# A fused attention and expert kernel: routing in groups of 4, 2 and 1 slots, the tile table planned beside the last placing, first table rows loaded earlier

## The chip, the cores and the metric

The kernel runs on one core of one Trainium2 chip. The metric is the device time of one execution in microseconds. Three runs of the kernel before gave 1291.06, 1292.98 and 1293.13 us; the median is 1292.98 us.

## The reference

64 images of 84 x 84 are cut into patches of 16 x 16 (25 each) and projected to 256 features; with 77 text rows this makes 102 tokens per image, 6528 in all. Then two blocks with residuals follow.

```python
h = concat(patches(x) @ W, txt)                     # 64 x 102 x 256
# attention: q, k of the normalised rows, l2-normed by head; 16 heads of 16
resonance = sigmoid((q @ k.T - 0.29514) * 15)
h = h + ((resonance * (q @ gq) * (k @ gk)) @ v) @ Wo + bo
# experts: 8 of them, the two best of each token, C = 2*2*6528/8 rows in each
logits = layernorm(h) @ Wg
idx1, idx2 = best two experts;  w1, w2 = their gates, normed to sum 1
pos1 = cumsum(mask1) - mask1                         # place in the expert's list
pos2 = cumsum(mask2) - mask2 + sum(mask1)
h = h + sum over both choices of w * (gelu(x @ W1[e] + b1[e]) @ W2[e] + b2[e])
```

Every token needs a place in its expert's list, and the places are counted over all tokens in order. No expert tile can start before the last token has its place.

## The kernel before, in words

The program has three blocks, and all engines leave one before the next begins. `prepare_and_tokenise` loads and splits the weights. `fusion_attention` works through 32 slots of two images each. `expert_tiles` works through 59 tiles of the expert lists, 50 of 256 rows and 9 of 128.

**The attention's pipeline.** `fusion_attention` is written out slot by slot, in a loop over s from 0 to TOTAL - 1 = 41, without a loop on the chip. In step s the engines work on different slots: loading and the first norm for s, the projections for s - 2, scores and collapse for s - 3, the output product for s - 4 (it gives `h2`), and the second norm, `x2` and the logits for s - 5. Each engine has its queue of instructions in that order; semaphores tie them together. The last slot's logits (slot 31) are copied in step 36 (line 1063).

**Routing.** Slots are routed in groups of 4. For the group that starts at slot 4g the kernel chooses the experts in step 4g + 9 (`route`, lines 880 to 894, on VectorE), counts ranks on TensorE in step 4g + 10 (`ranks`, line 600: 16 small products for 8 images), reads them (`read_ranks`, lines 899 and 900), and in the same step places the tokens (`place`, lines 911 to 932, on VectorE). `place` ends in `entry` and `slot_i`: what is written to the table in memory, and where. GpSimd then writes them with indirect DMAs (`scatter`, line 850), four per slot, so 16 per group. The last group of four is chosen in step 37 and placed in step 38; steps 39 to 41 hold only the rest of its scatters. The chains of dependent VectorE instructions of one step (the inverse square root of lines 134 to 138, `route`, `place`) are issued in turn by `in_turn`: each link waits only for its own last link.

**The normalised rows.** `keep_x2` (line 786, ScalarE) writes `x2`, SyncE stores it to `xln` (line 566), TensorE turns it. There is one buffer `x2`, so `keep_x2` of a slot waits until the store of the slot before has landed.

**The tile table.** After step 41's code VectorE runs `plan_tiles` (lines 387 to 444): from the counts per expert it works out, for each of 59 tiles, the expert, the first table row and the rows left. Every instruction waits for the one before it. Its scratch space lies in `qn` and `qk_sq`. GpSimd ends the block with a wait for all 128 scatters.

**The expert block's start.** GpSimd clears `b2_rows` (line 1158). SyncE then loads the bias rows (line 1143), reads a tile's first row into a register (line 1128) and loads the tile's table rows into `tab` (line 1151), two tiles ahead. VectorE makes row numbers of them (lines 1274 to 1276), GpSimd gathers the rows of `xln` (line 1173, one instruction per 128 rows; it first waits for the bias rows), TensorE turns them (line 1196) and runs both products (lines 1224 and 1211).

Of the kernel before, what the change touches and what calls it, by code (L numbers as in the profile page):

```python
# [20 lines left out]
F32 = mybir.dt.float32  # L21
BF16 = mybir.dt.bfloat16
I32 = mybir.dt.int32
# [25 lines left out]
GB = GROUP * PAIR  # L49
BIAS_PARTS = 3  # L50
# [316 lines left out]
def plan_tiles(nc, m, st, small, large):  # L367
# [10 lines left out]
    first, second, count, halves, full, begin, end, v_start, v_left, rest = [room(E) for _ in range(10)]  # L378
    whole_i = room(E).bitcast(I32)
    before = room(E * E).rearrange("p (a b) -> p a b", a=E)  # L380
    any_, expert, start, left, rows = [room(TILES) for _ in range(5)]
    own, other = [large[:, i * TILES * E:(i + 1) * TILES * E].rearrange("p (t e) -> p t e", e=E) for i in range(2)]
    n1, n2 = m.placed[:, 0:E], m.placed[:, E:2 * E]

    def share(x, shift):

        st.do(v.tensor_scalar(whole_i, x, float((1 << shift) - 1), None, ALU.add) if shift == HALF_BITS else v.tensor_copy(whole_i, x))
        st.do(v.tensor_scalar(whole_i, whole_i, shift, None, ALU.arith_shift_right))

    def queue(counts):  # L390

        st.do(v.tensor_tensor(before, m.below.rearrange("p (a b) -> p a b", a=E), counts.unsqueeze(1).to_broadcast([P, E, E]), ALU.mult))
        st.do(v.tensor_reduce(begin, before, AX.X, ALU.add))
        st.do(v.tensor_tensor(end, begin, counts, ALU.add))

    def assign(tiles, size):
# [4 lines left out]
        mine, work = own[:, tiles], other[:, tiles]  # L401
        st.do(v.tensor_tensor(mine, t_of, over(begin), ALU.is_ge))
        st.do(v.tensor_tensor(work, t_of, over(end), ALU.is_ge))
        st.do(v.tensor_tensor(mine, mine, work, ALU.subtract))
        st.do(v.scalar_tensor_tensor(out=v_start, in0=begin, scalar=float(-size), in1=v_start, op0=ALU.mult, op1=ALU.add))
        st.do(v.scalar_tensor_tensor(out=v_left, in0=begin, scalar=float(size), in1=v_left, op0=ALU.mult, op1=ALU.add))
        st.do(v.tensor_reduce(any_[:, tiles], mine, AX.X, ALU.add))
        for value, out in ((m.index_e, expert), (v_start, start), (v_left, left)):
            st.do(v.tensor_tensor(work, mine, over(value), ALU.mult))
            st.do(v.tensor_reduce(out[:, tiles], work, AX.X, ALU.add))  # L410
        st.do(v.tensor_tensor(rows[:, tiles], m.tile_no[:, 0:n], any_[:, tiles], ALU.mult))
        st.do(v.tensor_scalar(rows[:, tiles], rows[:, tiles], float(size), None, ALU.mult))

    HALF_BITS = P.bit_length() - 1
    st.do(v.tensor_scalar(first, n1, float(CAP), None, ALU.min))
    st.do(v.tensor_scalar(second, n1, -1.0, float(CAP), ALU.mult, ALU.add))
    st.do(v.tensor_tensor(second, second, n2, ALU.min))
    st.do(v.tensor_scalar(second, second, 0.0, None, ALU.max))
    st.do(v.tensor_tensor(count, first, second, ALU.add))
    share(count, HALF_BITS)  # L420
    st.do(v.tensor_copy(halves, whole_i))
    share(halves, 1)
    st.do(v.tensor_copy(full, whole_i))
    queue(full)
    st.do(v.tensor_scalar(begin, begin, float(FULL), None, ALU.min))
    st.do(v.tensor_scalar(end, end, float(FULL), None, ALU.min))
    st.do(v.tensor_tensor(full, end, begin, ALU.subtract))
    st.do(v.tensor_tensor(v_start, m.centre_e, first, ALU.subtract))
    st.do(v.tensor_copy(v_left, count))
    assign(slice(0, FULL), TILE)  # L430
    st.do(v.scalar_tensor_tensor(out=halves, in0=full, scalar=-2.0, in1=halves, op0=ALU.mult, op1=ALU.add))
    queue(halves)
    st.do(v.tensor_scalar(rest, full, float(TILE), None, ALU.mult))
    st.do(v.tensor_tensor(v_start, m.centre_e, first, ALU.subtract))
    st.do(v.tensor_tensor(v_start, v_start, rest, ALU.add))
    st.do(v.tensor_tensor(v_left, count, rest, ALU.subtract))
    assign(slice(FULL, TILES), P)
    st.do(v.tensor_tensor(start, start, rows, ALU.add))
    st.do(v.tensor_tensor(left, left, rows, ALU.subtract))

    for h in range(PARTS):
        st.do(v.tensor_tensor(m.valid[:, :, h], left, m.pos_p[:, h:h + 1].to_broadcast([P, TILES]), ALU.is_gt))
    st.do(v.tensor_copy(m.tile_info[:, 0, :], expert))
    st.do(v.tensor_copy(m.tile_info[:, 1, :], start))


def fusion_attention(nc, m, dram):
# [5 lines left out]
    PROJ, ATT, OUT, ROUTE, PLACE = 2, 3, 4, 5, 10  # L453
    TOTAL = SLOTS + PLACE
    RING = GROUP
    CHOOSE_AT, PLACE_AT = (PLACE - 1) % RING, PLACE % RING
    with ExitStack() as ctx:
# [12 lines left out]
        qk_sq = sb("qk_sq", [P, PAIR, 2 * D], F32)  # L470
        x1T = sb("x1T", [P, 2, PAIR, 2, KC, N], BF16)
# [26 lines left out]
        slot_f = sb("slot_f", [P, GB, 2], F32)  # L498
# [11 lines left out]
        rank_ps, count_ps = bQK1[:, 0:GB * W], bQK1[:, GB * W:(GB + 1) * W]  # L510
# [4 lines left out]
            lg_read masks_ready pos_done pos_read entry_ready scattered w_hi_ready w_lo_ready dve_steps2  # L515
            pad_zero bias_set ex_ready sg_ready h_again_loaded""".split()
        q = {n: sem(n) for n in names}
        h_loaded = [sem(f"h_loaded{i}") for i in range(2)]
# [8 lines left out]
        def run(eng, slot):  # L527
            for s in range(TOTAL):
                slot(s, s % RING, known(s))

# [13 lines left out]
        def _(sp):  # L544
# [7 lines left out]
            def slot(s, k, ok):  # L552
# [11 lines left out]
                if ok(OUT + 1, SLOTS):  # L564
                    sp.wait_ge(q["x2_ready"], o)
                    sp.dma_start(rows_of(dram["xln"], o - 1), x2[0:N]).then_inc(q["xln_stored"], 16)
# [7 lines left out]
            sp.wait_ge(q["xln_stored"], 16 * SLOTS)  # L574

        @block.tensor
        def _(pe):
# [18 lines left out]
            def ranks():  # L596


                mk = masks[0:N].rearrange("n b c e -> n (b c e)")
                add = lambda out, lhs, rhs, first, last: nc.tensor.matmul(out, lhs, rhs, start=first, stop=last, skip_group_check=True)  # L600
                add(rank_ps, m.tri[0:N, :], mk, True, False)
                for back in range(1, GB):
                    add(rank_ps[:, back * W:], m.ones[0:N, :], mk[:, 0:(GB - back) * W], False, back == GB - 1)
                for b in range(GB):
                    mm = add(count_ps, m.ones[0:N, :], mk[:, b * W:(b + 1) * W], b == 0, b == GB - 1)
# [810 lines left out]
```

## Time and profile before

| | |
|---|---|
| median of three runs | 1292.98 us |
| profiled execution, its own time | 1294.25 us |
| its span, first to last instruction | 1292.4 us |
| TensorE busy | 1175.0 us (91%) |
| TensorE weight loads busy | 987.0 us (76%) |
| VectorE busy | 847.6 us (66%) |
| ScalarE busy | 581.5 us (45%) |
| GpSimd busy | 444.5 us (34%) |
| mean granted TensorE clock | 0.953 |

The table is an average over the three blocks. The profile also shows the span in 40 slices of 32.3 us: TensorE is at 9 tenths or more in nearly all of them, but at 1 tenth in slices 19 and 20 (some 580 to 646 us), between the attention and the experts, where the slices' granted clock is 0.5.

### The profile page before, as it was taken

Reading aid. Unit: us, or ns where it says so; the run is one execution under the profiler, and the core shown is the slowest. Engines: PE = TensorE matmul, PEld = TensorE weight load, DVE = VectorE, ACT = ScalarE, POOL = GpSimd, SP = SyncE. Lnnn points to the kernel's source line nnn. Section 1 sums busy time; section 2 is a strip of 40 time slices with the busy share of each in tenths; the row PEclk is TensorE's granted clock in tenths of the full one; section 3 lists DMA queues with packets and bytes.
Section 4 is the critical chain, followed back from the end, with each engine's and each line's share of the span. In section 5 each row is a group of like instructions: output and inputs, shape, how many; then the busy total and the mean of one; then the engine's idle time right before and its main releaser. Section 6 shows DMA issues by size and latency. Waiting matters only on the chain.

```text
span 1292.4 us, 37747 instructions
## 1 busy us (share of the span) xinstructions
PE 1175.0 (91%) x12445; PEld 987.0 (76%) x12446; DVE 847.6 (66%) x2776; ACT 581.5 (45%) x1185; POOL 444.5 (34%) x357
## 2 busy tenths in 40 slices
PE   7489999999999999991199999999999999999885
PEld 5367888888788877771088888888888888888774
DVE  6768888888888989756155555555555555555453
ACT  4246666666666666650033333333333333333232
POOL 0000005060506050515424444444444444444432
PEclk9669999999999999985599999999999999999999
DMA  8312324342423253211113233223323322332321
GB/s 283 96 53 82 90 90 92 89 90 86 87 87 87 86 94 96 41 41 20 18 30 50 45 49 49 43 43 49 49 45 49 46 44 44 49 48 45 47 33 23
DMA packets 78750, 83.64 MB, mean 65 GB/s; under 512 B 26067, under 2 KB 69011, under 8 KB 78646
## 3 DMA queue, kind: packets, MB, share of 16 engines
q1 hardware_dynamic: 51718, 51.80, 15.2%
q0 software_dynamic: 25120, 28.80, 14.5%
q8 instruction: 67, 1.10, 0.4%
q10 hardware_dynamic: 1808, 1.64, 0.4%
q14 instruction: 37, 0.30, 0.1%
HBM read 51.74 MB, written 30.38 MB: 64 GB/s over the span
## 4 chain that ended last, share of the span: by engine, by line
PE 45%; DMA 2%; issue 2%; POOL 1%; DVE 0%; POOLq 0%; ACT 0%; SPq 0%; ACTq 0%; DVEq 0%
PE bY L1211 21%; PE bH L1224 21%; PE bX L1196 2%; DMA out_rows<-y,to_id 1%; DMA x<-xln_rows,from_id 1%; PE bY L1205 1%; POOL out_rows L1164 0%; DVE y L1300 0%; POOL x L1173 0%; DMA tab<-table_rows 0%; POOL b_rows L1158 0%; POOLq L1087 0%; ACT act_f L1247 0%; DVE act_hi L1289 0%; SPq L1128 0%
## 5 line engine op out<-in xcount | busy, mean ns | idle before, releaser
L1247 ACT ACTIVATE act_f<-bH,b 128x256 f32<-128x256 f32 (+1 forms) x472 | 190.1, 454 | 392.2 <-PE bH L1224 383.7
L850 POOL DMA_INDIRECT table_rows<-entry,slot_i x128 | 149.9, 1171 | 433.8 <-DVE entry L932 226.7
L1224 PE MATMUL bH<-xT,w_ffn_hi 128*128 128x256 bf16 (+1 forms) x1888 | 297.3, 266 | 1.7 <-DVE xT L1283 1.7
L1164 POOL DMA_INDIRECT out_rows<-y,to_id x109 | 180.1, 1652 | 307.6 <-DVE y L1300 155.1
L1289 DVE CAST act_hi<-act_f 128x512 bf16<-128x512 f32 (+1 forms) x236 | 96.0, 407 | 263.6 <-ACT act_f L1247 263.5
L1224 PE MATMUL bH<-xT,w_ffn_lo 128*128 128x256 bf16 (+1 forms) x944 | 247.2, 265 | 0.0
L1211 PE MATMUL bY<-w_ffn_hi,act_hi 128*128 x872 | 238.7, 274 | 0.2
L1211 PE MATMUL bY<-w_ffn_hi,act_lo 128*128 x872 | 238.5, 274 | 0.0
L1211 PE MATMUL bY<-w_ffn_lo,act_hi 128*128 x872 | 238.4, 273 | 0.0
L1224 PEld LDWEIGHTS bH<-xT,w_ffn_hi 128*128 x1888 | 176.9, 98 | 25.0 <-issue 2.3
L1290 DVE TENSOR_TENSOR act_lo<-act_f,act_hi 128x512 bf16<-128x512 f32 (+1 forms) x236 | 153.9, 652 | 8.1
L761 ACT ACTIVATE sig<-bS,sig_bias 102x816 f32<-102x816 f32 x128 | 120.4, 940 | 62.3 <-PE bS L633 60.5
L1173 POOL DMA_INDIRECT x<-xln_rows,from_id x109 | 109.4, 1003 | 55.9 <-issue 38.0
L633 PE MATMUL bS<-qkT 16*102 16x102 f32 x1024 | 100.0, 269 | 5.6 <-ACT sig L761 4.1
L1224 PEld LDWEIGHTS bH<-xT,w_ffn_lo 128*128 x944 | 92.6, 98 | 10.0 <-issue 0.2
L1211 PEld LDWEIGHTS bY<-w_ffn_hi,act_hi 128*128 128x128 bf16 x872 | 85.4, 98 | 16.1 <-issue 5.3
L1211 PEld LDWEIGHTS bY<-w_ffn_lo,act_hi 128*128 128x128 bf16 x872 | 85.6, 98 | 10.2
L1211 PEld LDWEIGHTS bY<-w_ffn_hi,act_lo 128*128 128x128 bf16 x872 | 85.6, 98 | 9.7
L633 PEld LDWEIGHTS bS<-qkT 16*102 16x102 f32 x1024 | 68.5, 164 | 30.0 <-issue 17.3
L633 PE MATMUL bS<-odd_qT,qkT 32*102 32x102 f32 x1024 | 90.6, 250 | 0.0
L1196 PE MATMUL bX<-consts,x 128*128 128x128 f32 x218 | 34.9, 280 | 55.4 <-DMA x<-xln_rows,from_id 47.2
L587 PE MATMUL bQK<-w_hi,x1T 128*102 128x512 bf16 x256 | 79.6, 394 | 0.0
(206 smaller groups left out, 2024.2 us busy)
## 6 DMA issues: line engine op xcount, KB each, us to landing
w_stage<-in_w_ffn SPq DMA_DIRECT2D x32, 512.0 KB
out_rows<-h SPq DMA_DIRECT2D x32, 204.0 KB
xln_rows<-x SPq DMA_DIRECT2D x32, 204.0 KB
h<-in_txt SPq DMA_DIRECT2D x32, 154.0 KB
h_again<-in_txt SPq DMA_DIRECT2D x32, 154.0 KB
pat<-in_patches SPq DMA_DIRECT2D x12, 384.0 KB, 5.4
table_rows<-entry,slot_i POOLq DMA_INDIRECT x128
x<-xln_rows,from_id POOLq DMA_INDIRECT x109, 2.8
```

Of the source, the lines that this page charges most:

```text
L587: mm = nc.tensor.matmul(out, x1T[:, at, b, x, kc, :], w[:, kc, cols], start=first and i == 0, stop=i == len(parts) - 1, skip_group_check=n ...
L633: mm = nc.tensor.matmul(bS[0:N, u, (2 * c + odd) * N:(2 * c + odd + 1) * N], qkT[rows, b, KC + c, :], (odd_qT if odd else qkT)[rows, b, c, ...
L761: nc.scalar.activation(sig[0:N, b, half].rearrange("n u j t -> n u (j t)"), bS[0:N, :, 0:4 * N], ACT.Sigmoid, bias=sig_bias[0:N, :], scale ...
L850: nc.gpsimd.indirect_dma_start(dram["table"], bass.IndirectOffsetOnAxis(ap=slot_i[0:N, PAIR * first + b, i:i + 1], axis=0), entry[0:N, PAI ...
L1164: nc.gpsimd.indirect_dma_start(dram["out"], bass.IndirectOffsetOnAxis(ap=to_id[:, k % 2, h:h + 1], axis=0), y[:, k % 2, h], None, compute_ ...
L1173: nc.gpsimd.indirect_dma_start(x[:, k % 2, h], None, dram["xln"], bass.IndirectOffsetOnAxis(ap=from_id[:, k % 2, h:h + 1], axis=0)).then_i ...
L1196: mm = nc.tensor.transpose(x_ps[:, c, h * P:(h + 1) * P], x[:, (k - UP) % 2, h, c * P:(c + 1) * P], m.ident_f)
L1211: mm = nc.tensor.matmul(out, a[:, at, f, rows], rhs, start=False, stop=f == FC - 1 and w is m.w_ffn_lo)
L1224: mm = nc.tensor.matmul(bH[b][:, f * TILE:f * TILE + P * row_parts(u)], lhs, xT[:, at, p, kc, 0:P * row_parts(u)], start=i == 0, stop=i == ...
L1247: ins = nc.scalar.activation(act_f[:, 2 * b + f, cols], bH[b][:, f * TILE:f * TILE + P * row_parts(u)], ACT.Gelu, bias=m.b1[:, bass.ds(e * ...
L1289: st.do(v.tensor_copy(act_hi[:, at, part, cols], act_f[:, part, cols]))
L1290: v.tensor_tensor(act_lo[:, at, part, cols], act_f[:, part, cols], act_hi[:, at, part, cols], ALU.subtract).then_inc(q["act_ready"], 1)
```

## The change

- The groups have 4 slots six times, then 2, 2, 2, 1 and 1. A group is chosen in step first + n + 5 and placed in step first + n + 6, so the last one is placed in step 38, and TOTAL is 39.
- Scatters are issued group by group as before; each group has its own semaphore.
- The second norm of the last slot is written to `x1`, so it no longer waits for the store of the slot before.
- `plan_tiles` becomes a chain that runs beside the last `place` by `in_turn`; inside it, full tiles and half tiles are two chains with scratch of their own. Independent instructions stand without a wait between them.
- After both parts are planned (`planned`), SyncE reads the first rows of tiles 0 and 1, waits for all scatters, and loads the table rows of both tiles, still in the attention's block. `tab` and its semaphores move to what both blocks share. GpSimd no longer waits for the scatters.

The diff, cut to its core:

```diff
+SIZES = [GROUP] * 6 + [2, 2, 2, 1, 1]
...
-    PROJ, ATT, OUT, ROUTE, PLACE = 2, 3, 4, 5, 10
-    TOTAL = SLOTS + PLACE
+    PROJ, ATT, OUT, ROUTE = 2, 3, 4, 5
+    groups = [(sum(SIZES[:i]), n) for i, n in enumerate(SIZES)]
+    choose_in = {first + n + ROUTE: (first, n) for first, n in groups}
+    place_in = {first + n + ROUTE + 1: (first, n) for first, n in groups}
+    TOTAL = max(place_in) + 1
+    LAST = SLOTS - 1
...
+        def rows_of_x2(g):
+            return x1 if g == LAST else x2
...
             sp.wait_ge(q["xln_stored"], 16 * SLOTS)
+            sp.wait_ge(q["planned"], 2)
+            starts = [first_row(sp, m, t, P * PARTS) for t in range(2)]
+            for i, n in enumerate(SIZES):
+                sp.wait_ge(scattered[i], 64 * n)
+            for t, start in enumerate(starts):
+                load_tab(sp, m, dram, start, t, PARTS)
...
-                        if late(n, 1):
+                        if n == LAST:
+                            act.wait_ge(q["x1T_done"], SLOTS)
+                        elif late(n, 1):
                             act.wait_ge(q["xln_stored"], 16 * n)
                             act.wait_ge(q["x2T_done"], n)
-                    ins = nc.scalar.activation(x2[0:N, b], h2[0:N, n % 2, b], ACT.Identity, bias=x2_shift[0:N, b:b + 1],
+                    ins = nc.scalar.activation(rows_of_x2(n)[0:N, b], h2[0:N, n % 2, b], ACT.Identity, bias=x2_shift[0:N, b:b + 1],
...
             def slot(s, k, ok):
+                for c, done in scatter_in[s]:
+                    wait_before_dma(pool, (q["pad_zero"], 1), (q["entry_ready"], done))
+                    for b in range(PAIR * (c % GROUP), PAIR * (c % GROUP + 1)):
+                        for i in range(2):
+                            nc.gpsimd.indirect_dma_start(dram["table"], bass.IndirectOffsetOnAxis(ap=slot_i[0:N, b, i:i + 1], axis=0),
+                                                         entry[0:N, b, i, :], None).then_inc(scattered[group_of[c]], 16)
             run(pool, slot)
-            pool.wait_ge(q["scattered"], 16 * 4 * SLOTS)
...
+                if s in choose_in:
+                    dve.wait_ge(q["lg_read"], sum(choose_in[s]))
+                    chains.append(route(*choose_in[s]))
+                if s in place_in:
+                    chains.append(place(*place_in[s]))
+                if s == TOTAL - 1:
+                    dve.wait_ge(q["qkT_done"], 2 * SLOTS)
+                    chains.append(plan_tiles(nc, m, st, qn[:].rearrange("p b c -> p (b c)"),
+                                             [t[:, g].rearrange("p b c -> p (b c)") for t in (qk4, h) for g in range(2)], q["planned"]))
...
+    left_over = [(full_tiles(), st.n), (half_tiles(), st.n)]
+    while left_over:
+        going = []
+        for chain, last in left_over:
+            st.eng.wait_ge(st.sem, st.base + last)
+            if next(chain, None) is not None:
+                going.append((chain, st.n))
+        left_over = going
+        yield True
...
+def first_row(eng, m, t, rows):
+    return eng.value_load(m.tile_info[0:1, 1, bass.ds(t, 1)], min_val=0, max_val=E * ROWS - rows)
+
+def load_tab(eng, m, dram, start, at, n):
+    eng.dma_start(m.tab[:, at, 0:n], dram["table"][bass.ds(start, P * n), :].rearrange("(h p) c -> p h c", p=P)).then_inc(m.tab_in[at], 16)
...
             def slot(s, k, ok):
-                if ok(0, TILES):
-                    if late(s, 2):
-                        sp.wait_ge(q["ids_ready"], s - 1)
+                if ok(0, TILES) and late(s, 2):
+                    sp.wait_ge(q["ids_ready"], s - 1)
                     n = row_parts(s)
-                    start = info(sp, 1, s, E * ROWS - P * n)
-                    sp.dma_start(tab[:, k % 2, 0:n], dram["table"][bass.ds(start, P * n), :].rearrange("(h p) c -> p h c", p=P)).then_inc(tab_in[k % 2], 16)
+                    load_tab(sp, m, dram, first_row(sp, m, s, P * n), k % 2, n)
```

## Rows read from the trace of the kernel before

**Rows 1.** Windows: us, busy (count) of each engine, granted clock, DMA share, GB/s.

```profile
600.00:620.00 20.00, 0.00 (x0) 0.00 (x0) 16.85 (x71) 0.00 (x0) 12.89 (x12) 0.50 0.04 1
...
750.00:1292.00 542.00, 519.00 (x4828) 455.41 (x4825) 291.82 (x786) 185.76 (x447) 241.15 (x180) 0.99 0.29 44
```

**Rows 2.** Timeline of GpSimd: start us, us, engine, line, operation [idle before, releaser].

```profile
405.40 1.07 POOL L850 DMA_INDIRECT table_rows<-entry,slot_i  x1 [5.91 <-issue]
...
573.81 1.07 POOL L850 DMA_INDIRECT table_rows<-entry,slot_i  x1 [35.74 <-DVE entry L932]
...
603.76 1.08 POOL L850 DMA_INDIRECT table_rows<-entry,slot_i  x1 [8.25 <-issue]
...
624.80 1.07 POOL L850 DMA_INDIRECT table_rows<-entry,slot_i  x1 [0.31 <-issue]
629.99 1.80 POOL L1158 MEMSET b_rows<- 128x2048 bf16 x1 [4.12 <-POOLq L457]
636.35 1.00 POOL L1173 DMA_INDIRECT x<-xln_rows,from_id  x1 [4.56 <-DVE kept L1276]
637.66 0.97 POOL L1173 DMA_INDIRECT x<-xln_rows,from_id  x1 [0.30 <-issue]
```

**Rows 3.** Timeline of VectorE, copies of the logits at the ends of steps.

```profile
388.00 0.17 DVE L1063 COPY logits<-bT 102x16 f32<-102x16 f32 x1
...
417.55 0.17 DVE L1063 COPY logits<-bT 102x16 f32<-102x16 f32 x1
...
450.67 0.17 DVE L1063 COPY logits<-bT 102x16 f32<-102x16 f32 x1
```

**Rows 4.** Timeline of VectorE, steps 33 to 38.

```profile
555.71 0.20 DVE L134 TENSOR_SCALAR inv<-squares 102x70 int32<-102x70 int32 x1
...
559.74 0.15 DVE L1051 SCALAR_TENSOR_TENSOR x_shift<-mv,inv 102x2 f32<-102x2 f32 x1
...
572.74 0.18 DVE L932 TENSOR_TENSOR entry<-top 102x16 f32<-102x16 f32 x1
...
582.54 0.20 DVE L134 TENSOR_SCALAR inv<-squares 102x70 int32<-102x70 int32 x1
...
585.23 0.16 DVE L1051 SCALAR_TENSOR_TENSOR x_shift<-mv,inv 102x2 f32<-102x2 f32 x1
...
596.13 0.19 DVE L893 CAST masks<-mask 102x64 bf16<-102x64 f32 x1
...
600.40 0.17 DVE L927 TENSOR_TENSOR top<-top 102x8 f32<-102x8 f32 x1
600.48 0.17 DVE L928 COPY entry<-token_id 102x16 f32<-102x16 f32 x1
...
601.28 0.18 DVE L932 TENSOR_TENSOR entry<-top 102x16 f32<-102x16 f32 x1
```

**Rows 5.** Timeline of ScalarE, the last second norm.

```profile
588.44 1.09 ACT L786 ACTIVATE x<-h,x_shift,inv 102x256 f32<-102x256 f32 x2 [7.05 <-DMA xln_rows<-x]
```

**Rows 6.** Timeline of VectorE, the plan's first, one wide and its last instruction.

```profile
601.87 0.17 DVE L415 TENSOR_SCALAR qn<-placed 128x8 f32<-128x8 f32 x1 [0.42 <-issue]
...
606.47 0.58 DVE L403 TENSOR_TENSOR qk_sq<-consts,qn 128x400 f32<-128x400 f32 x1
...
619.31 0.22 DVE L444 CAST tile_info<-qn 128x59 int32<-128x59 f32 x1
```

**Rows 7.** Instructions by tile: duration ns min/median/max, first and last start, for `table_rows`.

```profile
L850 POOL DMA_INDIRECT table_rows<-entry,slot_i x128: 1066/1072/2443, 198.8 to 624.8; - x128
```

**Rows 8.** The same view, SyncE's loads of `tab`.

```profile
L1151 SPq DMA_DIRECT2D tab<-table_rows x59: 337/378/445, 633.2 to 1250.0; - x59
```

**Rows 9.** Chain that ended last, the expert block's start: start us, us, what.

```profile
631.82 0.25 SPq L1143
...
633.19 1.90 DMA tab<-table_rows
...
635.59 0.76 issue
```

More of the change, by code:

```diff
@@ L364, in _, with plan_tiles @@
             st.settle()
-def plan_tiles(nc, m, st, small, large):
+def plan_tiles(nc, m, st, small, large, planned):
     v = nc.vector
@@ L400, in assign @@
         over = lambda ap: ap.unsqueeze(1).to_broadcast([P, n, E])
[L401 to L444, printed above, removed]
+        mine, w1, w2, w3 = [w.rearrange("p (t e) -> p t e", e=E) for w in work[i]]
@@ new lines, in assign @@
+        yield st.mark(v.tensor_reduce(expert[:, tiles], w1, AX.X, ALU.add))
+        st.mark(v.tensor_tensor(start[:, tiles], start[:, tiles], rows[:, tiles], ALU.add))
+        yield st.mark(v.tensor_tensor(left[:, tiles], left[:, tiles], rows[:, tiles], ALU.subtract))
+        st.mark(v.tensor_copy(m.tile_info[:, 0, tiles], expert[:, tiles]))
+        v.tensor_copy(m.tile_info[:, 1, tiles], start[:, tiles]).then_inc(planned, 1)
+        for h in range(PARTS):
+            ins = st.mark(v.tensor_tensor(m.valid[:, tiles, h], left[:, tiles], m.pos_p[:, h:h + 1].to_broadcast([P, n]), ALU.is_gt))
@@ new lines, in assign, with full_tiles, half_tiles @@
+        yield ins
+    def full_tiles():
+        yield from assign(0, slice(0, FULL), TILE, shift_in, count)
+    def half_tiles():
+        yield st.mark(v.tensor_tensor(full, end[0], begin[0], ALU.subtract))
+        st.mark(v.tensor_scalar(rest, full, float(TILE), None, ALU.mult))
+        yield st.mark(v.scalar_tensor_tensor(out=halves, in0=full, scalar=-2.0, in1=halves, op0=ALU.mult, op1=ALU.add))
+        st.mark(v.tensor_tensor(first, shift_in, rest, ALU.add))
+        st.mark(v.tensor_tensor(second, count, rest, ALU.subtract))
+        yield from queue(1, halves)
+        yield from assign(1, slice(FULL, TILES), P, first, second)
@@ new lines, in fusion_attention @@
+    choose_in = {first + n + ROUTE: (first, n) for first, n in groups}
+    place_in = {first + n + ROUTE + 1: (first, n) for first, n in groups}
+    TOTAL = max(place_in) + 1
+    LAST = SLOTS - 1
+    scatter_in = {s: [] for s in range(TOTAL)}
+    for placed_in, (first, n) in place_in.items():
+        per_slot = 1 if n == GROUP and first + n < SLOTS - 2 * GROUP else 2
+        for c in range(first, first + n):
+            scatter_in[placed_in + (c - first) // per_slot].append((c, first + n))
@@ L457, in fusion_attention @@
+    group_of = [i for i, n in enumerate(SIZES) for _ in range(n)]
+    cols_of = lambda first, n: slice(PAIR * (first % GROUP), PAIR * (first % GROUP + n))
     with ExitStack() as ctx:
@@ L594, in exact, with ranks @@
                 return mm
[L596 to L605, printed above, removed]
-                mm.then_inc(q["pos_done"], GROUP)
+            def ranks(first, n):
+                nb = PAIR * n
+                mk = masks[0:N, cols_of(first, n)].rearrange("n b c e -> n (b c e)")
+                add = lambda out, lhs, rhs, start, stop: nc.tensor.matmul(out, lhs, rhs, start=start, stop=stop, skip_group_check=True)
+                add(rank_ps(n), m.tri[0:N, :], mk, True, False)
+                for back in range(1, nb):
+                    add(rank_ps(n)[:, back * W:], m.ones[0:N, :], mk[:, 0:(nb - back) * W], False, back == nb - 1)
+                for b in range(nb):
+                    mm = add(count_ps(n), m.ones[0:N, :], mk[:, b * W:(b + 1) * W], b == 0, b == nb - 1)
+                mm.then_inc(q["pos_done"], n)
             def slot(s, k, ok):
@@ L1351, in __init__ @@
         self.placed = sb("placed", [P, 2 * E], F32)
+        self.tab = sb("tab", [P, 2, PARTS, 2], F32)
+        self.tab_in = [ctx.enter_context(nc.semaphore(f"tab_in{i}")) for i in range(2)]
         self.valid = sb("valid", [P, TILES, PARTS], F32)
```

203 lines of the change are left out of this document (109 added, 94 removed).

## The prediction

> **What bounds the kernel now.** I began with the 40 slices of the page: TensorE is full everywhere but at the joint between attention and experts. The windows say it in numbers [rows 1]: in the experts TensorE is busy for 519 of 542 us, and nothing in the change touches their products; from 600 to 620 us it does nothing at a granted clock of 0.50, while VectorE has 16.85 and GpSimd 12.89 busy us. So the change is worth what it shortens at the joint. There I went to the timelines. GpSimd's shows which of the two sets the end: the last group's 16 scatters start at 603.76 and the last issue ends at 624.80 + 1.07 = 625.87 [rows 2]. The plan runs beside them and is through at 619.31 + 0.22 = 619.53 [rows 6], 6.3 us earlier; it is covered. After the last scatter 4.12 us pass until the next block's first instruction (629.99), and the first gather comes at 636.35 [rows 2]. The chain to watch is therefore: last tokens placed, 16 scatters, change of block, first rows, first gather.
>
> **The change part by part.** The sum goes against the profiled execution's own 1294.25 us (1292.4 of span and 1.85 around it), 1.27 above the median of the runs, 1292.98.
>
> *More routing in the last loaded steps.* The group of four that was chosen in step 33 is now two of two, chosen in 31 and 33 and placed in 32 and 34. Two steps with a choose and a place take 450.67 - 417.55 = 33.12 us, two without 417.55 - 388.00 = 29.55 [rows 3]: 3.57 us for a pair of groups of four. Narrow instructions save little: 0.17 us for 8 or 16 columns against 0.19 and 0.20 for 64 and 70 [rows 4]. I take three quarters, 2.7, for the added pair, and 0.9 back for the one that becomes narrow: +1.8 us, between 0 (hidden in waits) and +3.6.
>
> *Step 35 gets a choose.* Its inverse square root alone ran from 582.54 to 585.23, 2.7 us; with a choose beside it, in step 33, from 555.71 to 559.74, 4.0 us [rows 4]. Two slots instead of four: I take 3.4, between these. The masks of slots 28 and 29 are then there at 582.54 + 1.8 + 3.4 = 587.7.
>
> *From masks to the first scatter.* In the last group of before the masks end at 596.13 + 0.19 = 596.32 and `entry` at 601.28 + 0.18 = 601.46 [rows 4]: 5.1 us for ranks, their reading and the placing. Step 36 does this at half width and with half the rank products, but with the choose of slot 30 in turn with it. I let the two cancel and take 5.1, between 4.2 and 6.2 (an estimate, one microsecond either way, about the 1.3 that a choose beside another chain cost above). `entry` at 592.8. GpSimd began 0.89 us after `entry` in one group (572.92 to 573.81) and 2.30 in the last (601.46 to 603.76) [rows 2, 4]; with GpSimd already waiting, 0.89 is nearer. First scatter at 593.7 instead of 603.76: **-10.1 us**.
>
> *Sixteen scatters.* Steps 36, 37 and 38 bring 8, 4 and 4, together 16 as before. The two single slots are placed some 5 us after one another, at about 598 and 603, before GpSimd wants them (593.7 + 8 x 1.38 = 604.7, then 610.2), so it runs without a gap: 625.87 - 603.76 = 22.1 us as before [rows 2], ending at 615.8. Here the issue of scatters is the floor: the routing could be faster and would change nothing after the first eight.
>
> *x2 in x1.* The last norm waited 7.05 us for a store and ran at 588.44 [rows 5]. Without the wait it would start after the shift, at about 588.0 by the delays above. It is worth nothing by itself: slot 31 is the last of the 16 scatters, with 5 us of slack. Without the edit the norm would be late with no harm up to that slack.
>
> *The plan.* Alone it took 619.53 - 601.87 = 17.7 us, 61 instructions by the code, each waiting for its last [rows 6]. In step 38, from about 599.8, it runs with the placing and in two chains. Bounds: ten wide instructions at 0.5 (0.58 less the 0.08 by which unwaited ones overlap), 51 narrow and some 24 of the placing at 0.08 (600.40 to 600.48 [rows 4]) are 11 us; the old plan behind the old placing (3.7) is 21.4. I take 14: planned at 613.8, before the last scatter (615.8 and its landing). Worth nothing, cost nothing; the upper end, 621.2, would cost up to 5 us.
>
> The Trainium skill (VectorE: DVE Perf Modes, section on the TRN2 errata) says that the latency of memory is exposed between instructions and that many small tiles pay it for each. Starts 0.08 us apart with durations of 0.17 [rows 4] disagree where no semaphore stands between; by the rule each narrow instruction would pay 0.17, the plan would take about 18.5 us and end at 618.3, and the sum would be some 1 to 2 us worse.
>
> *The early loads.* SyncE's two loads of table rows now stand between the last landing and the end of the block: two issues of 0.38 [rows 8], +0.8 (0 to +0.9). Behind the joint, the old first gather came 6.36 us after the clearing began (629.99 to 636.35): clearing 1.80, bias load, register, table load 1.90, row numbers, 0.76 of issue [rows 2, 9]. Now table and row numbers are ready, but the gather still waits for the bias load, issued at 631.82. Its landing isn't in the trace; by the table load's 1.90 it is there at 633.7, and the gather starts at 634.6: -1.7, between 0 (it may have landed just before 635.59) and -2.0. Together **-0.9**. `tab` of tile 1 was never what the first transposes waited for: the second gather, 637.66, follows the first by GpSimd's own pace [rows 2].
>
> *SyncE's queue.* Its new waits stand behind all of its stores, so nothing else is held; in the experts it starts with tile 2.
>
> Sum: -10.1 - 0.9 = -11.0; 1294.25 - 11.0 - 1.27 = **1282.0 us** on the scale of the runs.
>
> **The rivals.**
>
> *The scatters start late or stall: 1287.* All upper ends of the first three parts give 1.8 + 0.6 + 1.1 + 1.4 = 4.9 us. One GpSimd stall as the 5.91 at 405.40 [rows 2] inside the last 16 costs about the same, 5.6. For it: four or five new waits and another order of code. Against it: in the last two groups there was no such stall. 1282.0 + 5.
>
> *Planning ends last: 1285.* If two chains interleave worse than I count, SyncE's wait for `planned` replaces the scatters: at 18 to 21 us instead of 14 some 1 to 5 us. For it: VectorE had 16.85 busy of 20 us with the plan alone [rows 1].
>
> *The other side, VectorE holds up the scatters: 1303.* VectorE now has routing, placing and planning beside the scatters, and a scatter has taken up to 2.44 us instead of 1.07 [rows 7]. If all 16 did, they cost 16 x 1.37 = 21.9 us and the kernel takes 1282.0 + 21.9 = 1303.9; the change loses from a mean of 1.07 + 11.0 / 16 = 1.76 us on. Against it: the last 16 ran beside the plan's 61 instructions at 22.1 us altogether, 1.38 each [rows 2]. The Trainium skill (SBUF - State Buffer, section "SBUF: two separate sides") has such a rule: GpSimd cannot write its descriptors while VectorE is in a two-port mode. By that rule the price is the one above, and the 22.1 us beside the plan speak against it.
>
> *The edits do not reach the path: 1293.* If the bias load is late and the first eight scatters are held by something not in the trace (a wait on the group before, say), the last scatter ends where it did. Only that chain can do it, and the group before (placed in step 34, eight scatters, done by 587) is through.
>
> **How the numbers follow.** Forecast (1279 to 1284.5): 0.58. Scatters late or stalled, or the plan last (1284.5 to 1290): 0.22. Better (under 1279; all lower ends give 1294.25 - 1.27 - 11.0 - 1.8 - 0.7 - 0.9 - 0.3 - 0.8 = 1277.5): 0.08. No effect, within 0.2% of 1292.98 (2.6 us, about what a measurement can tell): 0.07. Slower: 0.05. Faster is 0.58 + 0.22 + 0.08 = 0.88. The range, 1277.5 to 1289, holds all but the stalled end and the last two.
>
> **What would show it.** Right: 16 scatters without a gap over 1 us from about 593.7 to 615.8; masks of slots 28 and 29 near 587.7; `tile_info` written before the last scatter ends; GpSimd's clearing near 621, the first gather 4.6 us behind it; TensorE's first turn near 629.4 instead of 640.4; the expert block of the same length. Wrong: a gap between the eight and the fours (then the placing sets the pace); SyncE's value loads after the last scatter (the plan is last); a first gather still 6.4 us after the clearing; steps 31 to 34 longer by more than 3.6 us together; or scatters of 1.8 us and more.

## The result and the profile after

The changed kernel took 1278.95 us (median of four runs, 1275.94 to 1281.40) against 1292.02 us for the kernel before on the same chip (four runs, 1290.39 to 1293.13). The ratio is 0.9894, with a 95% interval of 0.9865 to 0.9923. The forecast was 1282.0, in a range of 1277.5 to 1289.0. Here and below, a run that took over 1.5% longer than the fastest of its kernel is left out of medians, ranges and ratios (one each in E2, E5's first set and two of the sets of the kernel before, two in E7).

The profiled execution is the fastest of the four: 1275.94 us, with a span of 1274.1. On the page TensorE's busy time is nearly what it was (1171.3 us, 92%), VectorE has 2881 instructions instead of 2776, and the mean granted clock rose from 0.953 to 0.963. About two thirds of that is the shorter joint: 18.3 us less of span at 0.50 would alone give 0.96 (an estimate from the two spans), and the third set below has 0.959 for the same kernel. The joint is the stretch between attention and experts in which TensorE does nothing. The windows of the changed kernel (us; busy time and count of PE, PEld, DVE, ACT, POOL; granted clock; DMA share; GB/s):

```profile
600.00:620.00 20.00, 0.00 (x0) 0.00 (x0) 10.24 (x47) 0.00 (x0) 11.35 (x11) 0.50 0.05 2
620.00:640.00 20.00, 14.65 (x108) 12.04 (x109) 6.31 (x15) 5.70 (x11) 5.38 (x6) 0.72 0.14 35
750.00:1274.00 524.00, 500.90 (x4674) 439.53 (x4671) 280.42 (x755) 179.09 (x431) 234.44 (x175) 0.99 0.29 44
```

Against [rows 1] the joint is still there, with a granted clock of 0.50 (the lower level, 1.2 GHz), but TensorE is back by 620 to 640 us, where it had nothing before. The second of these windows in the kernel before, for comparison:

```profile
620.00:640.00 20.00, 0.00 (x0) 0.00 (x0) 0.79 (x6) 0.00 (x0) 9.38 (x9) 0.50 0.09 15
```

In the experts TensorE is busy for 500.90 of 524 us, and before for 519.00 of 542 [rows 1]: 0.956 and 0.958, the same. GpSimd's timeline shows where the joint became shorter (start, us, engine, line, operation, idle before it and releaser):

```profile
589.46 1.08 POOL L892 DMA_INDIRECT table_rows<-entry,slot_i  x1 [6.10 <-DVE entry L969]
...
610.55 1.07 POOL L892 DMA_INDIRECT table_rows<-entry,slot_i  x1 [0.30 <-issue]
615.85 1.80 POOL L1203 MEMSET b_rows<- 128x2048 bf16 x1 [4.23 <-POOLq L479]
619.63 1.00 POOL L1218 DMA_INDIRECT x<-xln_rows,from_id  x1 [1.97 <-DMA b_rows<-bias_part_rows]
```

TensorE's first products of the experts (the turning of the gathered rows), before and after:

```profile
640.41 1.12 PE L1196 MATMUL bX<-consts,x 128*128 128x128 f32 x4 [43.16 <-DMA x<-xln_rows,from_id]
623.67 1.12 PE L1241 MATMUL bX<-consts,x 128*128 128x128 f32 x4 [29.80 <-DMA x<-xln_rows,from_id]
```

Link by link against [rows 2]: the last 16 scatters start 14.30 us earlier (603.76 to 589.46); they take 22.16 us instead of 22.11; from the end of the last issue to the clearing there are 4.23 instead of 4.12; from the clearing to the first gather 3.78 instead of 6.36, so 2.58 less; TensorE's first turn follows 4.04 us later, at 623.67, instead of 4.06 later, at 640.41. Together -14.30 + 0.05 + 0.11 - 2.58 - 0.02 = -16.74 us. The expert block behind it was 1.6 us shorter in this execution (1274.1 - 623.67 = 650.4, before 652.0); in another execution of the same kernel it was 651.4.

So both parts of the change work where they were forecast to work, and the first, the earlier start of the scatters, is larger than the 10.1 us of the forecast. VectorE's timeline has its steps:

```profile
513.88 0.17 DVE L1104 COPY logits<-bT 102x16 f32<-102x16 f32 x1
...
572.60 0.17 DVE L1104 COPY logits<-bT 102x16 f32<-102x16 f32 x1 [0.81 <-PE bT L627]
...
581.31 0.20 DVE L136 TENSOR_SCALAR inv<-squares 102x70 int32<-102x70 int32 x1
...
584.43 0.17 DVE L926 CAST masks<-mask 102x32 bf16<-102x32 f32 x1
...
588.40 0.17 DVE L969 TENSOR_TENSOR entry<-top 102x8 f32<-102x8 f32 x1
...
608.28 0.17 DVE L416 CAST tile_info<-qn 128x9 int32<-128x9 f32 x1
...
615.89 1.79 DVE L1319 CAST from_id<-tab 128x2 uint32<-128x2 f32 x1 [7.29 <-PEq L479]
```

Steps 31 to 34 lie between the first two lines: 58.72 us; before they took 59.28 (514.68 to 573.96). Step 35's chain begins at 581.31 (before 582.54), the masks of slots 28 and 29 are there at 584.60, `entry` at 588.57. The plan's last row is written at 608.45, 3.2 us before the last scatter's issue ends (611.62). The last line, at the start of the expert block, was in no part of the forecast: a cast of two columns that took 1.79 us. It did not set the gather, which waited for the bias load (1.97 us of idle time, released by the load).

### The profile page after: what moved, and what is told of

Read it like the earlier page. It is cut to its first block and busy times, and to the rows that moved or that the text cites. A ratio compares the mean times of both kernels' runs of the same rounds, so it can differ in the third digit from the quotient of the medians.

```text
span 1274.1 us, 37863 instructions
## 1 busy us (share of the span) xinstructions
PE 1171.3 (92%) x12445; PEld 984.1 (77%) x12446; DVE 850.8 (67%) x2881; ACT 583.1 (46%) x1191; POOL 444.8 (35%) x357
## 3 DMA queue, kind: packets, MB, share of 16 engines
q0 software_dynamic: 25120, 28.80, 14.6%
```

## The experiments

Three sets of runs were made, each with the kernel before on the same chip: E1, E3, E4 and E6; then E0, E2, E7 and E5; then the changed kernel and E5 again, with E8. The chip of the second set took longer for every kernel, the kernel before included (1305.1 us), so these are compared only with each other, and their traces by distances within one trace.

The theory was that the issue of the last group's scatters is the floor of the joint, that the choice of group sizes moves its start, and that the early loads save a round trip behind it. The rivals were that the sizes are not what counts, or that the gain comes from the plan or from the buffer.

**E1: groups of four again, all else of the change kept.**

```diff
-SIZES = [GROUP] * 6 + [2, 2, 2, 1, 1]
+SIZES = [GROUP] * 8
...
-            scatter_in[placed_in + (c - first) // per_slot].append((c, first + n))
+            scatter_in[min(placed_in + (c - first) // per_slot, TOTAL - 1)].append((c, first + n))
```

The second pair of lines lets the last group's sixteen scatters end in the last step, as there is none behind it.

> All groups of 4 slots, all other parts of the change kept. Theory (the issue of the last sixteen scatters is the floor, so the end is the first of them plus 22.1 us): the last group is placed in step 38, entry near 598.5, scatters from 599.4 to 621.5, the clearing in the expert block near 625.8 instead of 615.85, about 10 us more than the changed kernel: 1289. Rival (the gain came from the plan beside the placing and from dropping steps 39 to 41): clearing within 3 us of 615.85, 1279 to 1282.

Measured: 1286.87 us (1285.71 to 1288.64), ratio to before 0.9953 (0.9930 to 0.9976); the kernel before took 1292.89 there. GpSimd's timeline, and ScalarE's last norm:

```profile
599.03 1.08 POOL L892 DMA_INDIRECT table_rows<-entry,slot_i  x1 [4.59 <-DVE entry L969]
...
619.94 1.07 POOL L892 DMA_INDIRECT table_rows<-entry,slot_i  x1 [0.30 <-issue]
625.25 1.80 POOL L1203 MEMSET b_rows<- 128x2048 bf16 x1 [4.24 <-POOLq L479]
629.17 1.00 POOL L1218 DMA_INDIRECT x<-xln_rows,from_id  x1 [2.12 <-DMA b_rows<-bias_part_rows]
```

```profile
584.36 1.09 ACT L826 ACTIVATE x<-h,x_shift,inv 102x256 f32<-102x256 f32 x2 [4.03 <-DVE x_shift L1092]
```

The scatters take 21.98 us again, and everything behind them moves with their start: the clearing comes 9.4 us later than in the changed kernel. The plan was through at 609.59, ten microseconds before the last scatter began, so it did not decide. What E1 keeps of the gain is 4.7 us at the first scatter (603.76 to 599.03) and 2.4 us between clearing and gather. Some 4 of these 4.7 us come with the norm's buffer: the last norm no longer waits for a store and runs at 584.36 instead of 588.44 [rows 5], and step 36's logits behind it come at 588.72 instead of 592.80. So with groups of four `x1` is worth something, though no run has fours with `x2` alone. The small last groups are worth 8 to 9 us of the change's 13: 1286.87 - 1278.95 = 7.9 on different chips (their kernels before within 0.9 us), 1286.87 - 1277.61 = 9.3 against E6, which ran in the same set and has the same last five groups.

**E6: pairs all the way.**

```diff
-SIZES = [GROUP] * 6 + [2, 2, 2, 1, 1]
+SIZES = [2] * 15 + [1, 1]
```

> Fifteen groups of 2 slots, then 1 and 1: the six groups of 4 are each split in two. Price of the prediction (2.7 us for an added pair of choose and place, 0.9 back for the narrower one: +1.8 per split): the logits' copy of step 30 comes 10.8 us later than the changed kernel's 513.88. Rival (two groups of two cost the steps about what one of four does, as steps 31 to 34 of the changed kernel suggest): within 2 us of 513.88, and the kernel's time within 2 us.

Measured: 1277.61 us (1277.01 to 1278.94), ratio 0.9890 (0.9870 to 0.9909). The copies of the logits at the ends of steps 10 and 30, from VectorE's timeline:

```profile
199.25 0.17 DVE L1104 COPY logits<-bT 102x16 f32<-102x16 f32 x1
...
512.78 0.17 DVE L1104 COPY logits<-bT 102x16 f32<-102x16 f32 x1
```

Twenty steps with one choose and one place in every two of them take 313.53 us; the kernel before, with one of each in every four, took 315.77 (198.91 to 514.68). Ten pairs of two cost no more than five pairs of four. This is against the prediction's price for an added pair, and for the rival. TensorE's busy time in these steps says why (the second number; first the kernel before, then E6):

```profile
198.91:514.68 315.77, 313.60 (x4016) 252.10 (x4012) 274.12 (x1056) 211.72 (x390) 96.31 (x81) 1.00 0.38 90
199.25:512.78 313.53, 313.30 (x4024) 252.21 (x4022) 281.46 (x1231) 214.19 (x401) 97.54 (x80) 1.00 0.36 91
```

TensorE is busy for over 99% of them in both, so VectorE's 175 added instructions lie beside it.

**E3: the last norm into x2, as before.**

```diff
-            return x1 if g == LAST else x2
+            return x2
...
-                        if n == LAST:
-                            act.wait_ge(q["x1T_done"], SLOTS)
-                        elif late(n, 1):
+                        if late(n, 1):
```

> The last slot's second norm goes back to x2 and waits for the store before it; the rest is the changed kernel. Theory (slot 31 is the last of sixteen scatters and has slack): the norm runs about 2 us later, entry of slot 31 near 599, still before GpSimd wants it at about 606; clearing at 615.9 within 1 us, the same time. Rival (steps 37 and 38 set the end through the plan): clearing 2 us later or more.

Measured: 1276.84 us (1276.12 to 1277.10), ratio 0.9879 (0.9860 to 0.9898). ScalarE's last norm, and GpSimd's scatters:

```profile
585.82 1.09 ACT L824 ACTIVATE x<-h,x_shift,inv 102x256 f32<-102x256 f32 x2 [1.81 <-issue]
```

```profile
588.38 1.08 POOL L890 DMA_INDIRECT table_rows<-entry,slot_i  x1 [6.07 <-DVE entry L967]
...
609.56 1.07 POOL L890 DMA_INDIRECT table_rows<-entry,slot_i  x1 [0.30 <-issue]
```

The last slot's logits came 6.52 us after slot 30's (583.66 to 590.18) instead of 4.65, and the norm came 1.9 us later behind step 34's logits (14.27 us instead of 12.39), so the wait exists, though the row does not name what released it. But the scatters run without a gap, 22.25 us, and the time is no worse. So beside single slots this edit is worth nothing that shows.

**E4: the old plan, one serial chain after the last step.** The body of `plan_tiles` is the one of before, with the two signals to SyncE.

```diff
-                    chains.append(plan_tiles(...))
...
+            st.settle()
+            plan_tiles(nc, m, st, qn[:].rearrange("p b c -> p (b c)"), qk_sq[:].rearrange("p b c -> p (b c)"), q["planned"])
```

> The plan of before, one chain with a wait after each instruction, after the last step; the rest is the changed kernel. Theory (the plan is covered only while it ends before the last scatter lands at about 613.6): placing ends at 597.2, the plan 17.7 us later at 615.3, row read and loads follow, clearing near 618.5, 2 to 3 us more than the changed kernel, 1281.5. Rival A (the plan was never on the path): no difference. Rival B (the plan's place was the main gain): 8 us more.

Measured: 1281.88 us (1279.31 to 1281.93), ratio 0.9920 (0.9901 to 0.9938). VectorE, SyncE and GpSimd of this kernel:

```profile
614.62 0.18 DVE L446 CAST tile_info<-qn 128x59 int32<-128x59 f32 x1
```

```profile
616.80 1.05 SPq L1116 DMA_DIRECT2D tab<-table_rows  x2
```

```profile
609.72 1.07 POOL L882 DMA_INDIRECT table_rows<-entry,slot_i  x1 [0.30 <-issue]
618.26 1.81 POOL L1192 MEMSET b_rows<- 128x2048 bf16 x1 [7.47 <-POOLq L469]
```

Now the plan is last: its end at 614.80, the loads 2.0 us behind it, the clearing 1.46 us behind the loads' start (2.13 in the changed kernel) and 7.47 us after the last issue instead of 4.23. The two chains beside the placing cover this; they are worth about 3 us (3.2 in the distance from the last issue to the clearing; 2.9 between the medians of E4 and the changed kernel on different chips, 4 to 5 against E6 and E3 of the same set), not because they are on the path but because the old plan would be.

**E0 and E2: the changed kernel again, and the first two loads back in the expert block.** In E2 SyncE still waits for the plan and the scatters in the attention's block; only the value loads and the two DMAs moved back.

```diff
-            starts = [first_row(sp, m, t, P * PARTS) for t in range(2)]
...
-            for t, start in enumerate(starts):
-                load_tab(sp, m, dram, start, t, PARTS)
...
-                if ok(0, TILES) and late(s, 2):
-                    sp.wait_ge(q["ids_ready"], s - 1)
+                if ok(0, TILES):
+                    if late(s, 2):
+                        sp.wait_ge(q["ids_ready"], s - 1)
```

> The changed kernel once more, beside the three that follow: 1277 to 1281. The places read from its first trace should return: 16 scatters 22.2 us long, the clearing 4.2 us after the end of the last issue, the first gather 3.8 us after the clearing's start; the absolute times may shift by 1 to 2 us with what comes before step 30.

> The first two table loads go back to the expert block; SyncE still waits for the plan and all scatters in the attention's block. Theory of the prediction (the loads cost SyncE 0.8 us at the end of the block and save the round trip): clearing 0.8 us earlier against the last scatter (3.4 us after its issue ends), first gather 6.4 us after the clearing instead of 3.8; net 1.8 us slower than the changed kernel. Rival (GpSimd's own end of block sets the change of block, since 4.24 us were seen with the loads and 4.12 in the kernel before without): clearing still 4.1 to 4.2 us after, net 2.5 us slower.

Measured: E0 1288.62 us (1281.25 to 1292.69), ratio 0.9863 (0.9813 to 0.9912); E2 1285.71 us (1283.74 to 1298.96), ratio 0.9878 (0.9820 to 0.9936). The times don't tell the two apart on this chip; the traces do, with one reserve: E2's traced run was its longest, 1305.43 us, so only its distances at the joint are used, with those of the kernel before beside them. GpSimd in E0, then in E2:

```profile
626.19 1.07 POOL L892 DMA_INDIRECT table_rows<-entry,slot_i  x1 [0.30 <-issue]
631.59 1.81 POOL L1203 MEMSET b_rows<- 128x2048 bf16 x1 [4.33 <-POOLq L479]
635.47 1.00 POOL L1218 DMA_INDIRECT x<-xln_rows,from_id  x1 [2.08 <-DMA b_rows<-bias_part_rows]
```

```profile
633.98 1.07 POOL L889 DMA_INDIRECT table_rows<-entry,slot_i  x1 [0.30 <-issue]
639.85 1.80 POOL L1201 MEMSET b_rows<- 128x2048 bf16 x1 [4.81 <-POOLq L479]
646.28 1.00 POOL L1216 DMA_INDIRECT x<-xln_rows,from_id  x1 [4.62 <-DVE kept L1319]
```

From the clearing to the gather E2 takes 6.43 us, as the kernel before did (6.36), and E0 3.88: the loads are worth some 2.6 us behind the joint. Ahead of it no cost shows: with them in the block the clearing follows the last issue by 4.33 us, without them by 4.81 (E2) and 4.12 (the kernel before). The 0.8 us that the prediction charged for SyncE's issues isn't there; a few tenths could hide in this spread.

**E7: no clearing at all.** The bias rows lie in three partitions; the product now reads only those, so that nothing has to be cleared.

```diff
-            sp.wait_ge(q["b2_zero"], 1)
...
-            nc.gpsimd.memset(b2_rows[:], 0.0).then_inc(q["b2_zero"], 1)
...
-                        nc.tensor.matmul(out, m.ones[:], b2_rows[:, bass.ds(e_down, 1), :]...
+                        nc.tensor.matmul(out, m.ones[0:BIAS_PARTS, :], b2_rows[0:BIAS_PARTS, bass.ds(e_down, 1), :]...
```

> The bias rows are multiplied over their 3 partitions only, so GpSimd clears nothing and SyncE loads them at the start of the expert block. Theory (the gather waits for the bias load, and the load for the clearing; VectorE's cast of row numbers took 1.79 us only because the clearing ran beside it): the first gather 2.0 us after the block's start instead of 3.8, the cast 0.17 us; 1.8 us faster than the changed kernel. Rival (the cast is slow as the first instruction after the change of block): cast still near 1.8 us, gather 2.8 us or more after the start, under 1 us gained.

Measured: 1305.54 us (ten runs, 1297.06 to 1313.07), ratio 1.0014 (0.9979 to 1.0050): 16.9 us slower than E0. VectorE at the start of the expert block, TensorE around one such product, its weight loads there, and the weight loads of 700 to 1200 us grouped by line (busy us, mean ns, idle before them), all of E7:

```profile
618.92 0.17 DVE L1317 CAST from_id<-tab 128x2 uint32<-128x2 f32 x1 [7.95 <-PEq L479]
```

```profile
801.26 0.27 PE L1254 MATMUL bY<-w_ffn_lo,act_hi 128*128 x1
801.47 0.28 PE L1248 MATMUL bY<-b_rows,ones 3*128 x1
801.68 0.28 PE L1254 MATMUL bY<-w_ffn_hi,act_hi 128*128 x1
801.80 0.27 PE L1254 MATMUL bY<-w_ffn_hi,act_lo 128*128 x1
```

```profile
801.16 0.10 PEld L1254 LDWEIGHTS bY<-w_ffn_lo,act_hi 128*128 128x128 bf16 x1
801.47 0.09 PEld L1248 LDWEIGHTS bY<-b_rows,ones 3*128 3x128 bf16 x1 [0.21 <-issue]
801.68 0.10 PEld L1254 LDWEIGHTS bY<-w_ffn_hi,act_hi 128*128 128x128 bf16 x1
```

```profile
L1248 PEld LDWEIGHTS bY<-b_rows,ones 3*128 3x128 bf16 x86 | 7.8, 91 | 16.3 <-issue 16.3
```

The same group in E0:

```profile
L1250 PEld LDWEIGHTS bY<-b_rows,ones 128*128 128x128 bf16 x88 | 8.6, 98 | 0.5
```

At the joint it did what was expected: the cast takes 0.17 us, and the first gather comes at 620.87, 1.95 after the cast (3.84 in E0, 631.63 to 635.47). The loss is in the experts: products follow one another every 0.11 us, but the one over three partitions starts 0.21 after the one before it and holds the next for 0.21. A product's weights are loaded 0.1 us before it starts (801.16 for the one at 801.26), but those of this product and of the next only as they start (801.47, 801.68). The weight loads show 16.3 us of idle time in 86 of them, 0.19 each; for the 109 of the whole kernel that would be 20.7 us (an estimate), and from the first gather to the end of the span E7 takes 674.3 us where E0 takes 655.4. A profile of the joint alone would have called E7 a gain.

**E5: four single slots at the end.**

```diff
-SIZES = [GROUP] * 6 + [2, 2, 2, 1, 1]
+SIZES = [GROUP] * 6 + [2, 2] + [1] * 4
```

> The last four slots are routed one by one (six groups of 4, two of 2, four of 1). Theory (issue of the last sixteen scatters is the floor): slot 28 is placed in step 35, its entry near 585.6, scatters from 586.5 to 608.7, clearing near 612.9, about 3 us less than the changed kernel. Rival (the plan ends last as soon as the scatters are earlier; its tile_info came at 608.4 and the loads 2.0 us later): loads wait for the plan near 610.5 and the clearing comes at 612 to 614; a gain under 2 us, with SyncE's loads more than 3 us after the last issue.

Measured on the second chip: 1288.40 us (1275.91 to 1294.05), ratio 0.9868 (0.9800 to 0.9935), not told from E0. The trace had the clearing 40.55 us after the logits of step 34 (583.24 to 623.79); E0 had 43.64 (587.95 to 631.59). So it was run again, on a third chip, together with the changed kernel:

> The changed kernel, as the measure for the two that follow: 1276 to 1281 where the kernel before takes 1291 to 1294; where that one is slower, the same ratio of 0.987 to 0.990.

> The last four slots routed one by one, as in e5_ones. There the clearing came 40.6 us after the logits' copy of step 34 and in the changed kernel 43.3 to 43.6. Theory (the joint alone decides): 2.7 to 3.1 us faster than the changed kernel. Rival (the time of a whole run hides it or the expert block gives it back): no difference between the two.

Measured: the changed kernel 1278.67 us (1276.91 to 1279.60), ratio 0.9884 (0.9862 to 0.9906); the single slots 1273.95 us by the median, with five of six runs from 1272.90 to 1274.43 and one at 1286.25, ratio 0.9867 (0.9831 to 0.9903). GpSimd, VectorE and SyncE of the single slots:

```profile
585.34 1.08 POOL L892 DMA_INDIRECT table_rows<-entry,slot_i  x1 [1.79 <-DVE entry L969]
...
606.53 1.07 POOL L892 DMA_INDIRECT table_rows<-entry,slot_i  x1 [0.30 <-issue]
612.60 1.80 POOL L1203 MEMSET b_rows<- 128x2048 bf16 x1 [5.00 <-POOLq L479]
```

```profile
608.93 0.16 DVE L416 CAST tile_info<-qn 128x9 int32<-128x9 f32 x1
```

```profile
611.13 1.06 SPq L1127 DMA_DIRECT2D tab<-table_rows  x2
```

The scatters now wait only 1.79 us for their first `entry` (6.10 in the changed kernel), and with the plan ending at 609.09, after the last issue (607.60), the loads and the clearing follow the plan (1.47 us from the loads' start to the clearing, as in E4). This is the next bound on both sides: the sixteen scatters follow the eight before them almost at once, and the plan ends last.

**E8: single slots, and VectorE clears.** The clearing is VectorE's first instruction of the expert block, as float32.

```diff
-            nc.gpsimd.memset(b2_rows[:], 0.0).then_inc(q["b2_zero"], 1)
...
+            v.memset(b2_rows[:].rearrange("p e d -> p (e d)").bitcast(F32), 0.0).then_inc(q["b2_zero"], 1)
```

> As e5_ones, and VectorE instead of GpSimd clears the bias rows, as its first instruction in the expert block. Theory (the first gather waits for the bias load, that for the clearing): the clearing takes 0.6 to 1.1 us on VectorE (an estimate from the wide instructions' 0.57 us for 400 columns), the gather comes 2.7 to 3.2 us after the block's start instead of 3.8, and the cast of row numbers takes 0.17 us: 0.6 to 1.1 us faster than e5_ones, some 3.5 us faster than the changed kernel. Rival (the gather is held by VectorE, whose row numbers now come behind the clearing): no gain over e5_ones.

Measured: 1273.55 us (1272.36 to 1275.09), ratio 0.9846 (0.9822 to 0.9871). VectorE, then GpSimd:

```profile
613.30 0.91 DVE L1301 MEMSET b_rows<- 128x1024 f32 x1 [3.64 <-PEq L479]
614.13 0.10 DVE L1319 CAST from_id<-tab 128x2 uint32<-128x2 f32 x1
```

```profile
606.95 1.07 POOL L892 DMA_INDIRECT table_rows<-entry,slot_i  x1 [0.30 <-issue]
616.25 1.00 POOL L1217 DMA_INDIRECT x<-xln_rows,from_id  x1 [8.23 <-DMA b_rows<-bias_part_rows]
```

The gather follows the block's first instruction by 2.95 us (3.74 in E5), as expected; but that instruction stood 5.28 us after the last issue's end, in E5 5.00, and the 0.4 us between the medians are within the spread of the runs. So E8 shows the step, not a gain. Both versions beat the changed kernel, by 4.7 and 5.1 us of medians.

## Why the prediction was right, and where it was off

The mechanism held: the issue of the last group's scatters is the floor, and what moved its start moved the end (E1). The signs were right and four terms mis-sized, all on the same side, so that nothing cancelled: two of them, masks to `entry` and clearing to gather, even lay beyond the bounds that were given for them. The whole stayed in the range, but near its lower end: 1278.95 is just below 1279, where the prediction's case "better" begins, to which it gave a chance of 0.08. By the medians the change gained 13.1 us, not 11.0. The changed kernel's execution of the third set (1279.0 us, close to the medians) shows their sum best: its first turn came at 625.79, 14.6 us earlier than before, where the forecast had 11.0. Of these 3.6 us, 1.1 lie before the start of step 35's chain, 1.1 between masks and `entry`, 0.7 in SyncE's loads and 0.9 between clearing and gather; step 35's chain gave back 0.1 (each rounded). The first execution was another 2.2 us earlier at the first scatter.

- *More routing in steps 31 to 34, +1.8.* Wrong. From step 30 to step 34 the changed kernel took 58.72 us in the profiled execution and 59.88 in that of the third set, against 59.28 before: -0.6 and +0.6. E6 shows why the price failed. The prediction took 3.57 us from two single stretches of [rows 3] and took three quarters of it for the narrower pair; but over twenty steps twice as many pairs cost nothing, since TensorE is busy for over 99% of them either way: the routing lies beside its work, and a longer pair of steps is made up by a shorter one. The lower bound, 0, was the right value: the two executions lie 0.6 us on either side of it.
- *Step 35's choose, masks 3.4 us after the chain's start at 582.54 + 1.8.* The length is right, 584.60 - 581.31 = 3.29. The start was not: 581.31 instead of 584.3. Of these 3.0 us, 2.4 are the term above (+1.8 forecast, -0.6 measured); 0.8 were there already at step 30 (513.88 against 514.68), and 0.1 went again behind step 34. In the third set the chain starts at 583.28 and step 34 ends 0.1 us later than before, so part of the first execution's lead is a difference between executions.
- *Masks to `entry`, 5.1.* Too long: 588.57 - 584.60 = 3.97, and 590.74 - 586.78 = 3.96 in the third set, below the lower bound of 4.2. The prediction let the half width and the added choose cancel; they did not. From the masks to the reading of the ranks it took 0.52 us (584.60 to 585.12), before 1.04 (596.32 to 597.36), and from there to `entry` 3.45 instead of 4.10, with the choose in turn. No run separates the two.
- *Lag to the first scatter, 0.89.* Right: 589.46 - 588.57 = 0.89. The first scatter came 4.2 us earlier than forecast; in the third set, at 591.62, 2.1.
- *Sixteen scatters without a gap, 22.1.* Right: 22.16, in E0 22.17.
- *x2 in x1, nothing.* Right (E3). It is so only with the single slots: there the wait is covered by the eight scatters before. With groups of four the last norm came 4 us earlier without it (E1).
- *The plan, 14 us from step 38's start, covered.* Right: from the reading of the ranks at 593.98 to 608.45 it took 14.5 with the placing. Its cover is thin. E4 shows what the old plan would cost, and in E5 the new one is last.
- *The plan by the Trainium skill's rule* (VectorE: DVE Perf Modes, section on the TRN2 errata), by which small instructions each pay a latency, was weighed at 18.5 us, with 0.17 us for each narrow one. It was the use of the rule that failed, not the rule: the section's table has 58 cycles and the columns, at 0.96 GHz, which is 0.07 us for eight columns (an estimate). The trace agrees with that: unwaited instructions of the plan start 0.09 us apart, though each lasts 0.17 and 0.16:

```profile
598.20 0.17 DVE L400 SCALAR_TENSOR_TENSOR qn<-qn 128x8 f32<-128x8 f32 x1
598.29 0.16 DVE L401 SCALAR_TENSOR_TENSOR qn<-qn 128x8 f32<-128x8 f32 x1
```

- *SyncE's loads ahead of the joint, +0.8.* Wrong, nothing that shows (E2): from GpSimd's last issue to the next block it took no longer with them (4.23 to 4.33 us in five executions, 4.89 in E6) than without them (4.12 and 4.81).
- *The first gather 4.6 us after the clearing.* Too long: 3.78, and 3.74 to 3.92 in the other runs with GpSimd's clearing and the early loads; so the saving was 2.6 us, beyond the -2.0 that the prediction gave as its bound. The bias load is issued 1.83 us after the clearing began, as before; but the gather starts 1.95 us behind that issue (617.68 to 619.63), where the forecast had 1.90 for the landing and 0.9 on top.
- *VectorE holding up the scatters*, the rival on the other side, did not appear: the longest of the 16 took 1.31 us, with routing, placing and plan beside them.

## What to carry to other kernels

Where the last part of a stage hands its work to a queue of fixed pace, price the start of that queue and its length apart: a faster producer helps only up to the first issue, and smaller last portions move that. Small instructions that are issued in turn beside another engine's work have a price only as far as they lengthen a step, so read it over many steps and not from two, and look whether the other engine is full there. A cover must be named with its slack: the plan's 3 us went with the next improvement.

## What the runs showed of the hardware

- A GpSimd clearing of 1.80 us held a small VectorE instruction until its end: the cast took 1.79 us in the changed kernel, 0.17 without the clearing (E7) and 0.10 with VectorE's own clearing (E8). Where it began later in the clearing it was held for less, 1.26 us in E5 (613.16 to 614.42; the clearing ended at 614.40). The Trainium skill (SBUF — State Buffer, section "SBUF: two separate sides") tells of a pair of ports that the two engines share, and that a GpSimd instruction or a VectorE instruction in a two-port mode, whichever begins first, keeps it for its whole length. The trace agrees: the clearing began at 615.85, the cast at 615.89, and the cast ended at 617.68 with the clearing (617.65); in which mode the cast ran, no row shows. In the other direction little shows: of the 16 scatters beside the plan two took 1.27 and 1.31 us instead of 1.07, one before 1.48, and all of them together 22.16 and 22.11.
- One product over 3 partitions among products over 128 costs 0.1 us before it and 0.1 behind it; neither its weights nor those of the product behind it are loaded ahead (E7). Why that is so was not tested.
- Where the plan did not end last, the attention's block ended 4.12 to 4.33 us after GpSimd's last issue in most runs, 4.81 in E2 and 4.89 in E6, with or without SyncE's two loads in that time. What fills this time is open.
